# A pre-norm attention and ternary FFN block: the same units in another order on four engines, with other PSUM banks

**Trace summary.** How to read it: one execution, slowest core, us unless ns; L and a number is a source line. 1 busy time by engine, 2 the same in 40 slices (tenths; PEclk the granted TensorE clock), 3 DMA queues, 4 the chain that set the end, 5 groups by cost and what they waited for, 6 DMA issues and landing times.

```text
span 125.6 us, 3963 instructions; the slowest of 8 cores (124.1 to 125.6 us)
## 1 busy us (share of the span) xinstructions
PE 119.4 (95%) x1584; PEld 95.0 (76%) x1584; DVE 80.9 (64%) x268; ACT 79.4 (63%) x132; POOL 55.3 (44%) x106
## 2 busy tenths in 40 slices
PE   6989979999999999999999999999999999999991
PEld 6958858876898758487786874769968776998980
DVE  0731379658998699898894699799834754213221
ACT  4031351399999899999688959794685537335400
POOL 7410070031003999307955278940586782124220
PEclk9999999999999999999999999999999999999999
DMA  3989999999999998100000000000000000000202
GB/s 93 252 247 296 339 345 303 331 332 330 330 295 277 303 331 249 73 5 0 3 5 3 5 5 0 0 5 0 5 0 5 0 5 0 0 5 0 84 5 84
DMA packets 6321, 15.53 MB, mean 124 GB/s; under 512 B 576, under 2 KB 832, under 8 KB 6304
## 3 DMA queue, kind: packets, MB, share of 16 engines
q1 hardware_dynamic: 6304, 15.29, 39.1%
HBM read 14.76 MB, written 0.52 MB: 122 GB/s over the span
## 4 chain that ended last, share of the span: by engine, by line
PE 81%; issue 8%; DVE 5%; DMA 2%; POOL 1%; POOLq 0%; DVEq 0%
PE ps L934 16%; PE ps L861 10%; PE ps L879 9%; PE ps L846 9%; PE ps L833 9%; PE ps L948 8%; PE ps L896 7%; PE ps L823 6%; PE ps L913 5%; DMA xa<-in_x0c 2%; DVE ps L644 2%; PE ps L868 1%; DVE stats L612 1%; POOL rstd L430 1%; PE ps L809 1%
## 5 line engine op out<-in xcount | busy, mean ns | idle before, releaser
L644 DVE CUSTOM_DVE_ANT_0 ps<-ps,future 128x256 f32<-128x256 f32 (+1 forms) x64 | 33.4, 592 | 3.6 <-PE ps L861 3.5
L545 ACT ACTIVATE probs<-ps 128x896 f32<-128x896 f32 (+1 forms) x24 | 19.8, 880 | 3.1 <-PE ps L879 2.8
L833 PE MATMUL ps<-xT,wk_sb 128*128 128x256 f32 x64 | 16.7, 383 | 0.8 <-DMA wk_sb<-in_wk 0.8
L846 PE MATMUL ps<-wv_sb,xT 128*128 128x256 f32 x64 | 17.2, 384 | 0.0
L879 PEld LDWEIGHTS ps<-q_sb,k_sb 32*128 32x128 f32 x384 | 11.8, 186 | 3.4 <-issue 1.3
L861 PE MATMUL ps<-k_sb,q_sb 32*128 32x256 f32 (+1 forms) x128 | 13.5, 515 | 0.3 <-issue 0.2
L879 PE MATMUL ps<-q_sb,k_sb 32*128 32x128 f32 (+1 forms) x384 | 13.3, 276 | 0.2 <-DVE mx L644 0.2
L506 POOL TENSOR_TENSOR il<-inter,ih 128x256 f16<-128x256 f32 (+1 forms) x12 | 7.5, 628 | 12.8 <-ACT ih L590 12.8
L833 PEld LDWEIGHTS ps<-xT,wk_sb 128*128 128x128 f32 x64 | 11.1, 189 | 2.7 <-DMA wk_sb<-in_wk 1.2
L533 ACT ACTIVATE k_sb<-ps,xa 128x256 f32<-128x256 f32 x16 | 8.1, 560 | 7.5 <-PE ps L833 7.3
L823 PEld LDWEIGHTS ps<-xT,wq_sb 128*128 128x128 f32 x64 | 10.1, 189 | 3.3 <-issue 2.3
(11 more groups left out here) (84 smaller groups left out, 255.1 us busy)
## 6 DMA issues: line engine op xcount, KB each, us to landing
wg_sb<-in_wg SPq DMA_DIRECT2D x4, 688.0 KB, 13.2
wu_sb<-in_wu SPq DMA_DIRECT2D x4, 688.0 KB, 19.3
wd_sb<-in_wd SPq DMA_DIRECT2D x5, 512.0 KB, 16.5
wk_sb<-in_wk SPq DMA_DIRECT2D x4, 256.0 KB, 9.0
wq_sb<-in_wq SPq DMA_DIRECT2D x4, 256.0 KB, 9.2
wo_sb<-in_wo SPq DMA_DIRECT2D x1, 1024.0 KB, 21.5
xa<-in_xk SPq DMA_DIRECT2D x3, 256.0 KB, 8.6
wv_sb<-in_wv SPq DMA_DIRECT2D x2, 256.0 KB, 5.1
```

Source lines behind the costliest of these rows:

```text
L545: act.activation(probs[qt][t % PROBS[qt]][:, 2 * n:2 * n + 2, 0:cols], pair, ACT.Exp, scale=HD ** -0.5).then_inc(exp_done[qt], 1)
L644: dve.tensor_tensor_reduce(out=part, in0=part, in1=future[:, lo:L], scale=1.0, scalar=NEG, op0=ALU.add, op1=ALU.max, accum_out=mx[blk % 2] ...
L833: i = mm(place(("k", half, n), 0, LQ), wk_sb[:, n, P * c:P * c + P], xT[:, c, LQ * half:LQ * half + LQ], start=(c == 0), stop=(c == NC - 1))
L846: i = mm(place(("v", late, n), 0, HF), xT[:, c, P * at:P * at + P], wv_sb[:, half, c, :], start=(c == 0), stop=(c == NC - 1))
```

**Timings so far.**

| what | value |
|---|---|
| median of 2 runs | 127.58 us (127.33 to 127.82) |
| profiled execution | 127.52 us, span 125.6 us (slowest core; 124.1 to 125.6 over the cores) |
| TensorE matmul busy | 119.4 us, 95% |
| TensorE weight load busy | 95.0 us, 76% |
| VectorE, ScalarE, GpSimd busy | 80.9, 79.4, 55.3 us |
| TensorE's share of the chain that ended last | 81% |
| idle before TensorE's matmul groups | L799 (filler) 1.1, L833 (keys) 0.8, L809 (transposes) 0.7, L861 (maxima) 0.3, L896 (weighted sums) 0.3, L879 (scores) 0.2 us |
| granted TensorE clock | full in all slices |
| DMA, busy share of 40 slices in tenths | 3989999999999998100000000000000000000202 |

**Reference program.**

```python
# x: (4, 512, 512) fp32; H = 32 heads of HD = 16
def attn(x):                       # called on layernorm(x)
    q, k, v = (x @ W.T + b for W, b in ((Wq, bq), (Wk, bk), (Wv, bv)))   # split in 32 heads
    scores = einsum('bhqd,bhkd->bhqk', q, k) / sqrt(HD)
    att = softmax(where(causal, scores, -inf))
    return einsum('bhqk,bhkd->bhqd', att, v) @ Wo.T + bo
def bitlinear(x, w):
    scale = mean(abs(w))
    return x @ (round(clip(w / (scale + 1e-5), -1, 1)) * scale).T
x = x + attn(layernorm(x))
h = layernorm(x)
x = x + bitlinear(bitlinear(h, w_gate) * bitlinear(h, w_up), w_down)     # inner width 1376
```

**Change tried.** All orders are permutations of the same units, and PE_BANKS gives other banks. The filler has 11 matmuls in place of 12. One sign unit of ScalarE gets another wait, on a count that ScalarE itself raises. Kinds of unit, their instructions, and the loads' order stay.

```diff
-FIRST_FILL = 12
+FIRST_FILL = 11
...
 PE_ORDER = (
-    'XXXXvvvkkXqvqqkvvkqkkkqkvXmqXvqVKKqKVQQKrVQQVsMQKKKKQQQMmukvvkqRvqqqvqqVqwVqkkSrVVsmkkkMQKkQKKKQQMMu'
-    'vVVVvVwrVVVSVRvvSmUSUsMrKKKKsuQQwRouSQoQooSMUUxUMggRgSSdOOUUUgdOOdgddddxdgdgggfgfddgeegeefefefefeeee'
-    'fffff')
+    'XXXXvvkvkXqkqvqqqkqvmkvkqqXXvKQQrQQvKksKKkVKKMqqVqVKVqMQkKQqQkQmuvkkvRvwqqSvqrVVVVsmkkkQkMKQKKKQQMMV'
+    'VvrvvvwVVVVuSRVVSmUSUsMrKKKKsuwQRQouSQooQoSMUUxUMggRSgSddOUUUgOOOgdddddxddggggdgeefdgfeegeeeffeffefe'
+    'ffeff')
 DVE_ORDER = (
-    'azaznnnnvazanqznmqrvQVMQMmRjjRqvwqrjVjmMQMMVwjrjVRvRjjmJJrMJRRjjjjjjjjQwbcMlMJJRpJpRJpJJJJJJJJJpbcpl'
-    'pppppyppyy')
+    'azaznnnnaqzaznvnmqrvQqMVqMQmRwjRjjjvrqVmMQMMvrwjVRjjVRjmJJJJrMRRjjjjjjjjwQbcMlJJMRpRpJpJJJJJJJJJpbcpl'
+    'ppppppypyy')
 ACT_ORDER = (
-    'XXXXkkXXKaxxaKaaaaeaakyyxxtttkKaaeaatayyyyEayyxxtKxxeetyytyyEthtgtgiEgiyyiyyEtgitgtihgigiggitgigiigi')
+    'XXXXkXXxxKaakaaKaakeayytxtxatkKaaaataeyyayyEyyxxtxxeKetytyyytEhgtgiEgiyyyytEtitgtigihtggggiigiigiigi')
 POOL_ORDER = (
-    'ppphpxxGGGXGGGxxGGdbXGGGGXXhGGxxXxxdGdXXdGXXTzXTXDiXTDXXXXTDiDiTTiziiiiiiii')
+    'ppppxhxGGGGGGxXxGXbGGdXXGhXGdxxXXGxxGdDGdGXGXzXXTTXTTiXDXXXTiDDiiziTiiiiiii')
 PE_BANKS = (
...
@@ def signs
+                if n == NC - 1:
+
+                    a.wait_ge(abs_ready, GU_RAW)
                 if n >= NC:
-
                     a.wait_ge(sign_ready, NC)
```

More of the change, by code:

```diff
@@ L139 @@
 PE_ORDER = (
-    'XXXXvvvkkXqvqqkvvkqkkkqkvXmqXvqVKKqKVQQKrVQQVsMQKKKKQQQMmukvvkqRvqqqvqqVqwVqkkSrVVsmkkkMQKkQKKKQQMMu'
-    'vVVVvVwrVVVSVRvvSmUSUsMrKKKKsuQQwRouSQoQooSMUUxUMggRgSSdOOUUUgdOOdgddddxdgdgggfgfddgeegefeefefefeeee'
-    'fffff')
+    'XXXXvvkvkXqkqvqqqkqvmkvkqqXXvKQQrQQvKksKKkVKKMqqVqVKVqMQkKQqQkQmuvkkvRvwqqSvqrVVVVsmkkkQkMKQKKKQQMMV'
+    'VvrvvvwVVVVuSRVVSmUSUsMrKKKKsuwQRQouSQooQoSMUUxUMggRgSSddOUUUgOOOgdddddxddggggdgeefdgfeegeeeffeffefe'
+    'ffeff')
 DVE_ORDER = (
-    'azaznnnnvazanqznmqrvQVMQMmRjjRqvwqrjVjmMQMMVwjrjVRvRjjmJJrMJRRjjjjjjjjQwbcMlMJJRpJpRJpJJJJJJJJJpbcpl'
-    'pppppyppyy')
+    'azaznnnnaqzaznvnmrvQqMVqMQmRwjRjjjvrqVmMQMMvrwjVRjjVRjmJJJJrMRRjjjjjjjjwQbcMlJJMRpRpJpJJJJJJJJJpbpcl'
+    'ppppppypyy')
 ACT_ORDER = (
-    'XXXXkkXXKaxxaKaaaaeaakyyxxtttkKaaeaatayyyyEayyxxtKxxeetyytyyEthtgtgiEgiyyiyyEtgitgtihgigiggitgigiigi')
+    'XXXXkXXxxKaakaaKaakeayytxtxatkKaaaataeyyayyEyyxxtxxeKetytyyytEhgtgiEgiyyyytEtitgtigihtggggiigiigiigi')
 POOL_ORDER = (
-    'ppphpxxGGGXGGGxxGGdbXGGGGXXhGGxxXxxdGdXXdGXXTzXTXDiXTDXXXXTDiDiTTiziiiiiiii')
+    'ppppxhxGGGGGGxXxGXbGGdXXGhXGdxxXXGxxGdDGdGXGXzXXTTXTTiXDXXXTiDDiiziTiiiiiii')
 PE_BANKS = (
[3 rows of a table removed]
[3 rows of a table added]
 def plan(order, kinds):
```

**Outcome.** Change in run time: +2.8%.

The changed kernel took 131.16 us (median of 11 runs, 130.15 to 132.59) against 127.31 us (10 runs, 126.96 to 127.82). The ratio is 1.0285 with a 95% interval of 1.0253 to 1.0317, clearly slower. It is not 131.16 over 127.31, because it leaves out four of the eleven runs, and the profiled execution (132.75 us), in which one core ran 2 to 3 us behind the others. So most of what follows is read on core 1 of the profiled execution, which is not disturbed.

What follows compares the result with a forecast made beforehand. The prediction took TensorE to bound the kernel: about 1.1 us net loss up to the transposes of tile 2, less 0.5 us won later, gives 0.6 us slower, 128.1 us, range 126.6 to 129.7.

Steps and rivals of the forecast that it cites:

- TensorE is the bound, little can be won, the shorter filler wins nothing.: Whole kernel: TensorE idles well under 1 us after 18 us; fewer filler matmuls win nothing, as the next transposes await VectorE.
- The first maximum comes too early and waits about 1.1 us.: TensorE there at about 14.6 us, but VectorE's query eviction lets the maximum start only at 15.9 to 16.0.
- Net loss of about 1.1 us up to the transposes of tile 2.: Stretch from 9 to 20 us: 0.43 + 0.3 + 1.1 us lost, 0.56 + 0.18 us won.
- the 0.56 us wait for tile 2: TensorE's old wait before transposing token tile 2, near 18.8 us after the change; claimed to vanish, 0.56 us won.
- A wait for the second block of Wq: Ahead of the first maximum: TensorE gets there at 14.9 in place of 14.6 us if that block is late.
- credited the change with 0.5 us: Waits near 62 to 65 us and at later scores: the earlier maximum starts the softmax chain sooner, winning 0.5 us.
- The strongest way to the other side, 126.4 us,: Key and query evictions finish in time, chunks fill early waits, later waits go too: 126.4 us; faster by over 2%: 0.02.
- the two that were counted on here: Waits credited as won up to tile 2's transposes: 0.56 us for tile 2, 0.18 us before the old first maximum.

**Why the prediction was wrong.**

It said 128.1 us, within 126.6 to 129.7, and most likely no change of over 2%. Measured were 131.16 us, a ratio of 1.0285 to the kernel before.

The main cause of the outcome: the new order starts the dependent units earlier than their inputs allow, and TensorE, which sets the time, waits in the first 24 us. Undisturbed cores (those at full clock) left 2.3 us more unworked before their first scores, 3.80 against 1.51 us from the first transposes on. (Unworked is the distance between the starts of matmul groups, less what their columns take at best.) With the lists of all engines put back to the old order and banks up to TensorE's 59 us, and all else as changed, undisturbed cores came from 128.0 back to 125.95 us, where the kernel before has 124.7, and the kernel from 131.16 to 128.66 us. The gain lies in the first 30 us: 2.31 us unworked there in place of 4.38.

- **TensorE is the bound, little can be won, the shorter filler wins nothing.** Right on the bound: TensorE is 93 to 95% busy in both, and no wait of before that could be taken away was long. The filler from 12 to 11 was not changed alone; with 14 in place of 11 undisturbed cores took 128.3 in place of 128.0 us, so one matmul is worth some 0.1 us there, as an estimate. But that the shorter filler could cost a core its clock was not thought of (last point).
- **The first maximum comes too early and waits about 1.1 us.** Right in kind, and wrong in the releaser. The forecast had it wait for VectorE's query eviction behind the statistics of tile 2. It waited 0.61 us for ScalarE, which needs 1.02 us for the two evictions of a key block; only two chunks stand between the last chunk of that block and the maximum. VectorE's eviction ended 0.34 us before ScalarE's on core 1 (14.31 against 14.65 us): the load of tile 2 was there at 12.98 us, and the 14.46 us of the forecast was that of the slowest core before. The first maximum wants two results, and I followed only one of them. With the maximum's inputs made earlier its wait went, but undisturbed cores won only 0.25 us and the kernel took 131.39 us, since the next unit waited instead.
- **Net loss of about 1.1 us up to the transposes of tile 2.** The size was off by half: 1.66 us. Missing was that a key chunk stood one query chunk behind the transpose that it reads (0.24 us on the view, 0.41 us of lost work with the restart). And the 0.56 us wait for tile 2, credited as won, was there to win only on the slowest of the eight cores before; the other seven show no such wait on the view. A wait for the second block of Wq was forecast at 0.3 us and came, at 0.1 to 0.6 us of lost work, on four of the seven undisturbed cores.
- **The step that failed: the sum ended at the transposes of tile 2.** Behind them I did not walk the two lists but credited the change with 0.5 us, because an earlier maximum "gives VectorE and ScalarE a start on the softmax chain". There was no such gain: from 30 to 70 us the two kernels left 3.77 and 3.89 us unworked. Instead 0.63 us were lost between tile 2 and the first scores (a key chunk one value chunk behind the transposes of tile 3, 0.40 us; the first scores for a query eviction that VectorE does behind two other jobs, 0.45 us), and 0.58 us between 70 and 95 us (mostly maxima that waited 0.47 us for the bank of the residual). With 1.66 in place of 1.1, and 0.63, 0.58 and 0.3 of small terms in place of minus 0.5, the sum is 3.2 us in place of 0.6.
- **The strongest way to the other side, 126.4 us,** had the early waits filled with chunks. None was. The forecast also had no rival for what happened: the same kind of wait at every dependent unit of the new order, at 0.25 to 0.6 us each.
- **What was not in the forecast at all: the clock of single cores.** In 12 executions 11 of 96 cores had a mean granted clock of 0.984 to 0.987 (5 of 56 in the seven runs that the ratio counts), and of the kernel before 1 of 168. On the profiled core that fell so, TensorE waited 2.2 us for the first block of Wk and then ran at half clock, 1.2 GHz, for 3.4 us. It costs the kernel about 0.4 us by an estimate: in those seven runs the slowest core stood at 129.2 us, the slowest at full clock at 128.8. With the third value chunk back ahead of the first key chunk no core of 32 was at the lower clock and the kernel took 130.30 us, 0.9 less; but with that chunk back and the maximum's inputs made earlier 6 of 32 were, and with the old lists up to 59 us 2 of 32, so the chunk does not explain it. The filler fits better. With 14 filler matmuls no core of 32 was at the lower clock (and the kernel took 130.99 us, hardly less); over all runs but those of one badly joined kernel, 26 of 288 cores were with 11 filler matmuls and 1 of 200 with 12 or 14. That 11 in place of 12 alone does it is not shown.

Three kernels took single waits away, and undisturbed cores took 127.75, 128.3 and 128.2 us, against 128.0 us with the change: the maximum's inputs made earlier (first stretch 2.54 to 1.30 us, the next one 1.26 to 2.27), four independent chunks behind the transposes (1.26 to 0.40, then 0.58 to 1.58), and a softer form of that (1.26 to 0.79, then 0.58 to 0.95). The unworked time up to 30 us was 4.1 to 4.8 us in all of them and 4.38 us with the change. Why is argued and not shown: the new order reaches its first scores 1.1 us earlier than the old one (23.36 against 24.42 us) with more idle time on the way, so some 3.3 us of independent chunks that the old order has ahead of them now stand behind. The chain of load, statistics, transposes, maxima and row evictions on the other engines has kept its length, and there is less work to cover it with.

**What to carry to other kernels.**

When the bounding engine runs a fixed list, count for each dependent unit how much independent work stands between it and each of its producers and the last reader of each of its banks, and compare that with the eviction (here 0.6 to 1.1 us, two or three chunks); do it for the whole list, as one more wait of 0.3 to 0.6 us per unit adds up. Bringing a unit forward on the engine that is the bound gained nothing here and spent the work that covers its wait. Taking away the wait that the profile names moves it to the next unit when several inputs come at about the same time, so sum the idle time over the stretch and don't judge by the one wait. Read a wait that you mean to win on all cores: of the two that were counted on here, one stood on two of eight cores and one on a single core. And count how many cores lose their clock, since the slowest core sets the time.

**What was unexpected of the hardware.**

Half clock came after idle time of TensorE of about 2 us. It also came after 4 us of it in a kernel whose lists were joined badly (the first part of each from the kernel before), where all 8 cores had it. Core 3 of the changed kernel:

```profile
7.44 1.10 PE L848 MATMUL ps<-wv_sb,xT 128*128 128x256 f32 x4
10.75 1.22 PE L835 MATMUL ps<-xT,wk_sb 128*128 128x256 f32 x2 [2.20 <-DMA wk_sb<-in_wk]
11.76 1.06 PE L848 MATMUL ps<-wv_sb,xT 128*128 128x256 f32 x2
12.62 1.06 PE L835 MATMUL ps<-xT,wk_sb 128*128 128x256 f32 x2
```

```profile
7.10:10.50 3.40, 1.45 (x7) 0.83 (x6) 0.16 (x1) 0.86 (x3) 0.00 (x0) 1.00 0.68 205
10.50:13.90 3.40, 3.15 (x9) 2.51 (x9) 0.00 (x0) 0.00 (x0) 0.00 (x0) 0.50 1.02 367
```

A chunk takes 0.86 us from start to start in place of the 0.43 us at full clock, at a granted clock of 0.50, 1.2 GHz; the core ended 3 us behind the others, and the load itself had come late there. The Trainium skill, "TensorE: Matmul & The Clock Gate", What's actually happening, says that the array's clock is set to 1.2 or 2.4 GHz by how busy it has been, and the rows agree. In the profiled executions of the changed kernel and of the experiments five cores lost the clock in the first 15 us. Core 3 above is the exception among them; the other four lost it right behind the idle time between the filler and the first transposes: 1.67, 1.88 and 1.92 us in the kernel with the maximum's inputs made earlier, and 1.91 us in one with other chunks between the transposes of tiles 2 and 3. The first of those kernels, core 2:

```profile
3.61 1.89 PE L801 MATMUL ps<-ones 128*128 128x128 f32 x11
7.42 1.45 PE L811 MATMUL ps<-ident,xa 128*128 128x128 f32 x6 [1.92 <-DVE xa L623]
```

The same idle time did not always cost the clock: core 5 of the changed kernel kept it after 1.8 us at that place.
